# Attention sums of a graph network: block maxima read through a fixed buffer, VectorE's jobs reordered, one eviction fewer on VectorE while the matrices are built

**Trace summary.** The page is one execution under the profiler, slowest core; times in us unless marked ns, Lnnn a source line. Parts: engine busy times, 40 slices in busy tenths (PEclk is TensorE's granted clock), DMA queues, the critical chain, the costliest instruction groups (busy, mean ns, idle before and its releaser), DMA issues. The chain is left out here.

```text
span 6261.8 us, 149363 instructions
## 1 busy us (share of the span) xinstructions
PE 4717.4 (75%) x58935; PEld 3294.4 (53%) x58935; DVE 3616.6 (58%) x3920; ACT 2090.1 (33%) x5585; POOL 3076.3 (49%) x2864
## 2 busy tenths in 40 slices
PE   1555776777496958999848899867987889666764
PEld 1444665666353434444427888864544444356664
DVE  5877998888502046666667766771002000289997
ACT  0222225777200018988846655650000000000000
POOL 0000005888464717777615555544371636057775
PEclk9666998889798969999977777877998899789998
DMA  5886665777597929888824544436895989356664
GB/s 150 259 252 215 235 234 221 288 288 287 205 363 255 362 83 351 331 318 328 316 97 187 187 167 151 184 125 240 317 358 200 328 311 354 123 178 230 233 233 144
DMA packets 526191, 1516.56 MB, mean 242 GB/s; under 512 B 70918, under 2 KB 382280, under 8 KB 459208
## 3 DMA queue, kind: packets, MB, share of 16 engines
q1 hardware_dynamic: 433226, 1355.76, 59.8%
q0 software_dynamic: 65856, 102.87, 5.0%
q10 hardware_dynamic: 26656, 51.39, 2.2%
HBM read 1084.81 MB, written 425.00 MB: 241 GB/s over the span
## 5 line engine op out<-in xcount | busy, mean ns | idle before, releaser
L211 POOL DMA_INDIRECT gate_b<-mv_rows,mv_idx x1568 | 1780.8, 1136 | 517.0 <-issue 480.9
L1406 PE MATMUL ps_h<-ring,h 128*128 128x512 bf16 (+1 forms) x4116 | 865.4, 364 | 191.1 <-DMA ring<-adjT_s 151.1
L1406 PEld LDWEIGHTS ps_h<-ring,h 128*128 128x128 bf16 x4116 | 388.7, 100 | 635.7 <-issue 274.5
L3018 POOL TENSOR_TENSOR g_msg<-g_msg 128x455 f32<-128x455 f32 x343 | 470.4, 1378 | 395.1 <-DVE g_msg L2869 395.0
L2988 ACT ACTIVATE g_msg<-g_psg,g_expw 128x64 f32<-128x64 f32 x2401 | 532.1, 361 | 338.5 <-PE g_psg L2941 322.8
L1456 DVE COPY high<-ps_h 128x512 f32<-128x512 f32 x42 | 29.1, 692 | 1001.9 <-PE ps_l L1411 1001.9
L3277 POOL TENSOR_TENSOR q_msg<-q_msg 128x448 f32<-128x448 f32 x343 | 488.2, 1433 | 156.3 <-DVE q_msg L3188 156.3
L1445 ACT COPY low<-ps_l 128x448 f32<-128x448 f32 x42 | 22.4, 532 | 1613.9 <-PE ps_l L1411 1613.9
L841 POOL IOTA f_spare_i<- 128x8 int32 x1 | 0.1, 134 | 915.5 <-POOLq L106 915.5
L1411 PE MATMUL ps_l<-ring,h 128*64 128x448 bf16 x4116 | 445.4, 356 | 0.0
L196 POOL DMA_DIRECT2D mv_rows<-gate_d x196 | 111.4, 568 | 569.6 <-issue 485.7
(11 more groups left out here) (383 smaller groups left out, 10066.1 us busy)
## 6 DMA issues: line engine op xcount, KB each, us to landing
ring<-adjT_s SPq DMA_DIRECT2D x196, 1568.0 KB, 11.2
ring<-adj_s SPq DMA_DIRECT2D x98, 1568.0 KB, 11.1
adj_s<-m_strip SPq DMA_DIRECT2D x49, 1568.0 KB
adjT_s<-m_strip SPq DMA_DIRECT2D x49, 1568.0 KB
g_rows<-src_hot SPq DMA_DIRECT2D x49, 1568.0 KB, 10.6
g_rowd<-dloc_d SPq DMA_DIRECT2D x49, 1568.0 KB, 6.9
q_rows<-src_hot SPq DMA_DIRECT2D x49, 1568.0 KB, 6.6
q_gates<-gate_b SPq DMA_DIRECT2D x343, 224.0 KB, 3.2
```

What stands on the lines that cost most here:

```text
L211: nc.gpsimd.indirect_dma_start(gate_b, bass.IndirectOffsetOnAxis(ap=mv_idx[:, b, k:k + 1], axis=0), mv_rows[:, b, k * D:(k + 1) * D], None ...
L1406: nc.tensor.matmul(sums(ps_h[:, bank, h], h), h3[:, k, 0:P], moving(t, h), start=k == 0, stop=k == NT - 1)
L3018: nc.gpsimd.tensor_tensor(msg[:, b, 2, :], msg[:, b, 1, :], upper(b, 1), ALU.subtract).then_inc(last, 1)
```

**Old kernel.**

| what | value |
|---|---|
| median of 3 runs | 6240.73 us (6235.69 to 6282.45) |
| profiled execution, own time | 6263.53 us |
| profiled execution, span | 6261.8 us |
| mean granted TensorE clock | 0.855 of full speed |
| busy: PE, DVE, ACT, POOL | 75%, 58%, 33%, 49% |
| building of the matrices | 1012 to 1621 us of the span |
| attention sums (`l1_gather`) | 3277 to 4180 us of the span |

**Task.**

```python
h = jnp.maximum(_layernorm(x, axis=-1), 0.0)
x = x + _L1_gnn_ref(h, src, dst, ...)

def _L1_gnn_ref(nodes, senders, receivers, We_k, We_b, Ws_k, Ws_b, Wr_k, Wr_b, Wa_k, Wa_b):
    ...
    logits = jnp.einsum('ehm,mo->eho', x, Wa_k) + Wa_b
    seg_max = jax.ops.segment_max(logits, receivers, num_segments=n)
    unnorm = jnp.exp(logits - seg_max[receivers])
    denom = jax.ops.segment_sum(unnorm, receivers, num_segments=n)
    weights = unnorm / denom[receivers]
    msg = (weights * edges).reshape(edges.shape[0], H * HEAD_DIM)
    out_nodes = jax.ops.segment_sum(msg, receivers, num_segments=n)
    return out_nodes
```

**Change tried.**

`peak` is laid out with the 49 source entries of a destination block side by side. Ahead of each block, ScalarE copies the block's 196 values per partition from an address that depends on the loop counter into a fixed buffer, `near`, and the 49 matmuls of `ends_of` read `near` at fixed addresses. VectorE does `pick_d` after the fourth subtraction of a block in place of the second, and the first part of `hots_of` one chunk later. ScalarE's copies in `l1_peaks` write with a stride. In `build_blocks` VectorE evicts units 8, 10 and 12 of 14 where it evicted 7, 9, 11 and 13; ScalarE evicts the rest.

```diff
@@ build_blocks
-        ON_DVE = (7, 9, 11, 13)
+        ON_DVE = (8, 10, 12)
@@ l1_peaks, scalar
-                        nc.scalar.copy(top_v[:, lo * NT:hi * NT], ps[:, k, 0:(hi - lo) * NT]).then_inc(raised, 1)
+                        by_block = top_v[:].rearrange("p (d s) -> p s d", s=NT)[:, lo:hi, :]
+                        nc.scalar.copy(by_block, ps[:, k, 0:(hi - lo) * NT].rearrange("p (s d) -> p s d", d=NT)).then_inc(raised, 1)
@@ l1_gather
+            near = sb("g_near", [P, NT, 4], BF16)
...
@@ l1_gather, vector: step
                             if more:
-                                if u == 1:
-                                    pick_d(i, J + 1)
                                 if u == 2:
                                     peaks_of(i, J + 1)
+                                if u == 3:
+                                    pick_d(i, J + 1)
                                 if u == 5:
                                     shift_of(i, J + 1)
                             if after:
-                                if u == 3:
+                                if u == 4:
                                     hots_of(i, J + 2, slice(0, 12))
@@ l1_gather, tensor: ends_of
-                        own = peak[:].rearrange("p (s d) a -> p d s a", d=NT)
+                        pe.wait_ge(nears, number(i, J, 1))
                         for n in range(NT):
-                            rows = own[:, bass.ds(number(i, J), 1), n, :].rearrange("p d a -> p (d a)")
-                            mm = nc.tensor.matmul(tops[:, n, :], hot[J % 3][:, n // GP, :, n % GP], rows, start=True, stop=True,
+                            mm = nc.tensor.matmul(tops[:, n, :], hot[J % 3][:, n // GP, :, n % GP], near[:, n, :], start=True, stop=True,
                                                   skip_group_check=True)
@@ l1_gather, scalar
+                    def nearest(i, J):
+                        if not (isinstance(i, int) and number(i, J) == 0):
+                            act.wait_ge(ends, number(i, J))
+                            act.nop(nofuse=True)
+                        mine = peak[:].rearrange("p (d s) a -> p d (s a)", s=NT)[:, bass.ds(number(i, J), 1), :]
+                        nc.scalar.copy(near[:].rearrange("p s a -> p (s a)"), mine.rearrange("p d f -> p (d f)")).then_inc(nears, 1)
...
                     def step(i, J, more):
                         for u in range(U):
+                            if u == 0 and more:
+                                nearest(i, J + 1)
                             scale(i, J, u)
...
+                    nearest(0, 0)
                     expo(0, 0)
```

More of the change, by code:

```diff
@@ L2756, in l1_gather @@
             at_end = logits[:].rearrange("p (d s) -> p d s", s=NT)
-            pl, iv, picks_d, hots, ends, chain, maxed, spread, shifted, exped, gath, scaled, rest, last, scat, outed, summed, fin = (
-                sem(f"g_{n}") for n in ("pool", "iota_s", "picks_d", "hots", "ends", "chain", "maxed", "spread", "shifted",
+            pl, iv, nears, picks_d, hots, ends, chain, maxed, spread, shifted, exped, gath, scaled, rest, last, scat, outed, summed, fin = (
+                sem(f"g_{n}") for n in ("pool", "iota_s", "nears", "picks_d", "hots", "ends", "chain", "maxed", "spread", "shifted",
                                         "exped", "gathered", "scaled", "rest", "last", "scattered", "outed", "summed", "fin"))
```

**Predicted.** The prediction took TensorE's order to bound the attention stage, with VectorE's 647 us as the next floor. Attention's 173 us and building's 10 us came off: 6241 - 173 - 10 = 6058 us, range 6005 to 6130.

**After the run.** Faster: a run takes 2.9% less time than it did.

The changed kernel takes 6070.17 us (median of 3 runs, 6066.73 to 6070.94) against 6240.73 us. The ratio is 0.9706, with a 95% interval of 0.9642 to 0.977. The forecast was 6058 us.

A forecast was written before the change was run, and what follows sets the result against it.

The forecast's parts named there:

- the computed address: Attention stage: computing each matmul's address, not the weights' layout, makes small matmuls take 133 ns; fixed, 28 to 60 ns.
- ScalarE's copy: Attention stage: the copy into the fixed buffer costs ScalarE some 0.4 us a block, for which it has room.
- all 49 blocks had slow matmuls: Attention stage: fixed addresses save TensorE 3.6 to 5.1 us in each block, 49 x 5.1 or about 250 us at most.
- the slow stretch also costs speed afterwards: Attention stage: seven scatters behind the slow matmuls run at half the clock, 1.32 us; perhaps 1 us to gain.
- TensorE's order bounds the stage: Attention stage before the change: TensorE, busy 789 of 903 us, sets its length through its order.
- the later pick: Attention stage: picking later gives the row's DMA more time; no saving was counted for it.
- VectorE's floor: Attention stage after the change: VectorE's 647 busy us become the limit, with some 35 us of start-up and waits.
- building, 29 us and not 10: Building stage: moving evictions off VectorE wins 10 us, as GpSimd's gate moves end at 1605.5, 15 us before the stage.
- The attention stage's 730 us: Attention stage: expected at about 730 us after the change, 173 less than its 903.

**Why the prediction was right in its total and wrong in its parts.**

**The outcome.** The kernel went from 6240.7 to 6070.2 us, 171 us less, where 6058 us was forecast. The main cause is the attention stage, 147 us shorter, and it takes two parts of the change together: the block maxima read at fixed addresses, and VectorE's new order, with the pick (the comparison that makes a one-hot matrix of the block's row of destinations) moved behind the maxima. From one block to the next, and for the stage up to its last addition, it took:

| kernel | 25 unrolled blocks | 24 looped blocks | stage |
|---|---|---|---|
| before | 17.0 us | 19.4 us | 922.6 us |
| before with fixed addresses alone | 17.0 us | 17.0 us | 859.6 us |
| changed with the old order | 17.0 us | 17.0 us | 859.8 us |
| before with the new order alone | 15.3 us | 20.9 us | 908.7 us |
| changed | 15.3 us | 15.3 us | 775.7 us |

The whole kernel, against 6252.5 us of before on the same chip, took 6193.5 us with fixed addresses alone (59 less; every block read the maxima of the first, so these were wrong) and 6244.0 us with the new order alone (8.5 less). On the stage the two bring 63 and 14 us alone, and 147 together. The blocks of the table sum to 25 x 1.7 + 24 x 4.1 = 141 us.

**Right: the computed address is what made 49 matmuls take 6.5 us.** It was argued from a scatter with the same weights at 116 ns a matmul with 195 columns. With the address alone fixed, and layout and strides as before, the 49 took 1.4 us. ScalarE's copy, counted at 0.4 us a block, took 0.34 us.

**Wrong: that all 49 blocks had slow matmuls.** The step took a rate from one block in the middle (133 ns a matmul) and multiplied the saving by 49 blocks, about 250 us off TensorE. Only the 24 blocks inside the hardware loop read their block number from a register; the 25 unrolled ones took 1.38 us already. The true figure is 24 x 5.1 = 122 us, less than the stage won; with the address alone fixed TensorE was busy about 130 us less.

**Half right: that the slow stretch also costs speed afterwards, perhaps 1 us a block.** (Its product, 49 x 5.1, leaves this out.) Right behind the slow matmuls the granted clock is 0.50, the lower of its two levels (1.2 GHz of 2.4), from 3843.4 to 3848 us for one, and seven scatters take 1.32 us in place of 0.81. But in an unrolled block of before, whose small matmuls are fast, it is 0.50 as well, from 3355 to 3361 us, behind 2.28 us in which TensorE waits for GpSimd. So fast matmuls alone gave almost nothing back: the stage's clock was 0.80 with the addresses fixed, 0.78 before. It is 0.90 where the new order meets fast matmuls, in the unrolled blocks with the new order alone and in the changed kernel, and 0.77 where it meets slow ones.

**Wrong: that TensorE's order bounds the stage.** That holds at most for the looped blocks. In the 25 unrolled ones TensorE had no slow stretch and a block still took 17.0 us. The traces show a ring there: the 49 matmuls that bring the maxima back to the edges (spread) free the row of destinations, a DMA refills it so that the pick starts about 7 us later, then come the pick of 2 us, the rest of VectorE's jobs, and the next spread.

**Put at nothing: the later pick.** The prediction said that it gives the row's DMA more time, which is so, and left it out of the sum. With the whole change but the old order, VectorE waited 57 us for that DMA and 74 us for the spread, against 3 and 3 us; all blocks took 17.0 us, and the kernel 6163.2 us, by the two ratios 94 us more than with the new order. The first half of the one-hots was moved together with the pick, and no run parts the two.

**Wrong in size: VectorE's floor.** The order of limits was right: VectorE is what bounds the stage after, busy 726 of 769 us. But its 647 us of before (652 for the stretch that answers to these 769) were taken as fixed, and they grew by 75. Three subtractions with two inputs each grew by 99 us in all (299.6 to 321.5 us, 15.6 to 66.8 us, and 14.2 to 40.2 us), while a few others, the pick above all, shrank. The second handles one element for each partition; its mean went from 160 to 681 ns. With GpSimd's own subtraction cut to a seventh of its columns (the rest of that part of the sums left out) the same three took 230.1, 15.6 and 11.3 us, and a block 12.6 us. With the whole change but the old order they took 303.0, 15.6 and 11.2 us; with the new order alone 322.4, 40.9 and 39.5 us. So VectorE's time grew because the new order lets its short instructions meet GpSimd's. In the changed kernel 91 of the 98 subtractions of one element start while GpSimd's is running and take 721 ns in the mean; the other 7 take 159. The Trainium skill, "SBUF — State Buffer", section "Who interferes with whom", says that `tensor_tensor` with both inputs in SBUF contends with GpSimd's reads and that the later of the two blocks fully. The trace agrees: 0.16 us alone, 0.68 us on average, and no growth of the reduction out of PSUM (0.30 us). It is the later one that pays here: VectorE's one-hot comparisons, never started while GpSimd works, keep their 1.81 us, and a GpSimd subtraction that starts just after one (3704.17 us behind 3703.95 us in one block) takes 2.3 us in place of 0.95.

**Wrong in size: building, 29 us and not 10.** The forecast read the end of GpSimd's last gate move, an indirect DMA (1605.5 us, 15 us ahead of the stage's last eviction out of PSUM), as a fixed time. It did become the end: in the changed kernel the last eviction is done at 1575.7 us, the last move at 1587.9 us, and with one turn of moves taken out the next stage starts at 1586.2 in place of 1598.4 us. But the moves themselves ended 17.6 us sooner, with as many of them. Where that time came from is read from the traces, not tested: the 256 indirect DMAs of the stage took 449.0 us of GpSimd before and 432.4 us after (what their index copies gained, 15 us, went into another wait), and the last twenty of them ran at 0.97 us each with VectorE's one-hots done, where before 3 to 4 us ones stood among the last to the end. The evictions alone, put into the kernel before, brought 36 us (26 to 46) on the whole kernel and 28 us on the stage.

**Luck in the total.** The attention stage's 730 us were not added up from the terms given: a floor of 647 us with 35 us of start-up and waits makes 682, and the text gives no source for the other 48 us. The errors in the stage offset each other (too much from the matmuls, nothing from the order, a floor 75 us too low), and what was left, 26 us too much there and 19 us too little in building, nearly cancelled in the total.

**What to carry to other kernels.**

When a stage is partly unrolled and partly looped, read one block of each kind before a rate is multiplied by the number of blocks; the unrolled blocks are a free experiment on what the loop's registers cost and on what bounds the stage without them. A floor from an engine's busy time holds only while its instructions meet the same neighbours: a reordering moves VectorE's two-input operations onto GpSimd's and lengthens both. Where two limits lie close (19.4 and 17.0 us a block here), each half of a change brings little alone, and one half can even slow the blocks that the other half was for.

**What was not expected of the hardware.**

A VectorE subtraction of one element for each partition takes 160 ns, and 721 ns on average where GpSimd's subtraction is already running; GpSimd's own subtraction of 128x455 takes from 0.94 to 2.5 us. A matmul of 4 columns goes at 28 ns with a fixed address and at 133 ns with one taken from a register, where the trace has a register instruction of 46 ns with each. GpSimd's indirect DMAs of the building stage took at most 1.04 us where no one-hot comparison of VectorE ran beside them, and 2.5 to 2.7 us in the mean, up to 4.1, where one did. Behind such slow matmuls TensorE's granted clock fell to the lower level, and seven scatters took 1.32 us in place of 0.81; it did the same behind waits of 2.3 us, so that either cause alone kept the stage near 0.80, and only without both did it reach 0.90.
